# One tile of chunks ahead of a new unit's first row, GpSimd's table steps in earlier gaps, and more warming matmuls

## The chip, the cores and the metric

The kernel runs on the 8 cores of one Trainium2 chip. Each core computes its own 1,024 rows of the output, and no core talks to another. A time is in device microseconds (us), of the slowest core.

## The reference

One layer of a graph attention network over 8,192 nodes with 256 features, 8 heads of 32, and a dense 8,192 x 8,192 adjacency matrix with weights:

```
h    = relu(layernorm(x))
g    = (h @ W.T).reshape(n, 8, 32)
attn = s_src[:, None, :] + s_dst[None, :, :] + adj[:, :, None] * We[:, 0] + be
attn = where(adj > 0, attn, -inf)
attn = softmax(leaky_relu(attn, 0.2), axis=1)
out  = x + einsum('ijh,jhd->ihd', attn, g) + h @ Wr.T + br
```

`s_src` and `s_dst` are per node and head, from `g` with `a_src` and `a_dst`.

## The kernel before

The program has a prologue and a main part. The five engines run code of their own, and the order on each is written out by hand.

**Prologue**, a loop over the 64 tiles `t` of 128 nodes. SyncE (SP) loads `x` in 17 parts and the first units of the adjacency matrix (`load_raw`), and stores the weighted features of four tiles at a time (`store_table`). VectorE (DVE) takes the statistics of tiles some 18 ahead (`stat`, `aggregate`), reads each tile's projection (`rest`, L985), adds the residual for the first 8 tiles (`rs`, L989), and weighs pairs of tiles (`weigh`, L1011). GpSimd (POOL) turns the statistics of 8 tiles at a time into a scale and a shift (`root(g)`, four operations, L638 to L644; L640 is the power), adds `x` and the bias for the first 8 tiles (`with_residual`, L633, semaphore `xb_ready`), prepares the logits of 16 tiles at a time (`quarter`, `split`), and in between makes the tables of the first three units in four steps each (`tables(u, step)`: step 0 is L613, L615, L617; step 1 L621; step 2 L624; step 3 L627). ScalarE (ACT) normalises (`normal`, L776; for the first tile of each eight it waits for `root`) and moves the transpose (`flipped`, L783). TensorE (PE) transposes (`flip_x`, L1287) and projects (`project`, L1317; for the first 8 tiles also L1325, which waits until the residual of the tile ahead of it is read). PE may be at most five tiles ahead of what DVE has weighed. The table `TABLE_STEPS` says behind which tile of GpSimd's loop each table step stands; what stands behind it in the loop waits for it.

**Main part.** The nodes are worked through in 44 units of 4 or 6 tiles, for 256 output rows at a time. Unit `u` has 8 rows, one for each head `m`. A row is: PE adds the logits of head `m` onto the adjacency tile in PSUM (`row`, L1370), DVE forms the score with the table (`score`, L1045), ACT takes the exponential (L836). The chunks are PE's matmuls of the exponentials with the features (L1421) and for the denominators (L1418). Two units run interleaved: each (u, m) has a slot, and behind the row of each slot PE issues the chunks that are due, in the steady state three tiles of one kind. A tile is 4 heads. Before the first row of a new unit, PE waits until ACT has put the unit's adjacency tiles into PSUM (`inject`, L804), which waits for the last score of the unit two before it. Rows of one unit share a PSUM tile, so PE's row waits for DVE's score of the row before. While only unit 1 is running, PE issues four warming matmuls on zeros behind each of three rows (`keep_warm(WARM)`, L1343).

Of the kernel before, what the change touches and what calls it, by code (L numbers as in the profile page):

```python
# [12 lines left out]
P = 128  # L13
# [7 lines left out]
T = N // P  # L21
# [32 lines left out]
XPARTS = [(0, 2), (2, 4)] + [(t, t + 4) for t in range(4, T, 4)]  # L54
XFIRST = 9
ROOTS = [(0, 2), (2, 4), (4, 8)] + [(t, t + 8) for t in range(8, T, 8)]
TABLE_STEPS = {7: (0, 0), 9: (0, 1), 10: (0, 2), 12: (0, 3), 14: (1, 0), 17: (1, 1), 20: (1, 2), 23: (1, 3),
               28: (2, 0), 33: (2, 1), 39: (2, 2), 47: (2, 3)}
SEL_AT = 1
LATE = 48  # L60
EARLY_ROWS = {LATE + 3 + 2 * m: m for m in range(H - 1)}
WARM = 4
# [4 lines left out]
def slot(u, m):  # L67

    return 16 * (u // 2) + 2 * m + STEP * (u % 2)
# [6 lines left out]
def size_of(u):  # L76
    return SIZES[u // UB][u % UB]


def first_tile(u):  # L80
    return sum(SIZES[u // UB][:u % UB])


def stats_until(t):

    return min(T, 8 + 2 * (t + 1) if t < OT else t + 18)
# [50 lines left out]
def gat_layer(nc, x, adj_t, W, We, be, a_src, a_dst, br, W_t, Wr_t, out):  # L137
    ctx = ExitStack()
    with ctx:
        def sb(name, shape, dt=F32):  # L140
            return ctx.enter_context(nc.sbuf_tensor(name, shape, dt))
# [36 lines left out]
        zeros = sb("zeros", [P, 512], BF16)  # L178
# [99 lines left out]
        flip = [V[1][:, 2 * IB:4 * IB], V[1][:, 4 * IB:]]  # L278
# [140 lines left out]
        def _(sp):  # L419
            def load_x(n):  # L420
                lo, hi = XPARTS[n]
                sp.dma_start(xs[:, lo:hi, :], x[lo * P:hi * P, :].rearrange("(t p) c -> p t c", p=P))\
                  .then_inc(x_here[n], 16)
# [10 lines left out]
            def load_raw(u):  # L434
                ib, first, size = u // UB, first_tile(u), size_of(u)
                if u >= 2:
                    sp.wait_ge(tables_ready, u - 1)
                    sp.wait_ge(injected, u - 1)
                    if u >= 4:
                        sp.wait_ge(last_injected, u - 3)  # L440
                sp.dma_start(raw[:, u % 2, 0:size], adj_t[first * P:(first + size) * P, ib * IB:(ib + 1) * IB]
                             .rearrange("(n p) i -> p n i", p=P)).then_inc(adj_here[u % 2], 16)
# [17 lines left out]
            def store_rs():  # L460
                sp.wait_ge(rs_ready, OT)
                sp.dma_start(resid_dram.rearrange("(t p) c -> p t c", p=P), rs).then_inc(rs_stored, 16)
# [16 lines left out]
                    sp.dma_start(row_dram.rearrange("t h j -> (t h) j"), q_full[:, 0:P]).then_inc(quarter_stored, 16)  # L479

            load_raw(0)
            for n in range(5, XFIRST):
                load_x(n)
            for b in range(NB):
                if b == OT // BT:
                    store_rs()
                if b:
                    store_table(b - 1)
                    if XFIRST + b - 1 < len(XPARTS):
                        load_x(XFIRST + b - 1)  # L490
                if b == 1:
                    load_raw(1)
                if b == 4:
                    sp.wait_ge(rs_stored, 16)
                    first = first_tile(2) * P
                    sp.dma_start(third_adj.rearrange("p (n i) -> p n i", i=IB),
                                 adj_t[first:first + size_of(2) * P, 0:IB].rearrange("(n p) i -> p n i", p=P))\
                      .then_inc(third_here, 16)
                for g in range(2):
                    if b == (g + 1) * QT // BT + 3:  # L500
                        store_quarter(g)
                first = b - QT // BT - 3
                if first == 0:
                    sp.wait_ge(quarter_stored, 64)
                    sp.wait_ge(drow_ones, 1)
                    for k in range(HS_RING):
                        sp.wait_ge(hs_stored[k], 16)
                if 0 <= first < 3:

                    for j in range(STRIPS):  # L510
                        sp.dma_start(drow[j * HALF + first * H:j * HALF + (first + 1) * H, :, :]
                                     .rearrange("h b (q j) -> h (b q) j", j=P),
                                     split_dram[first, 0:OT].rearrange("q h j -> h q j")).then_inc(drow_here, 16)
                elif 3 <= first < 3 + SEL_RING:
                    sp.wait_ge(sel_ready, 2 * (first - 2))
                    load_sel(first - 3)
                    for n in range(PAIR_RING - 4):
                        if min(PAIRS[n][0], SEL_RING - 1) == first - 3:
                            load_pair(n)
                if b == 14:  # L520
                    load_raw(2)
# [67 lines left out]
        def _(gp):  # L589
# [102 lines left out]
            for t in range(T):  # L692
                for g, (lo, hi) in enumerate(ROOTS):
                    if g >= 3 and hi <= stats_until(t) and (t == 0 or hi > stats_until(t - 1)):
                        root(g)
                if 2 <= t + 2 < OT:
                    with_residual(t + 2)
                for g in range(NQ - 1):
                    if t == (g + 1) * QT:
                        quarter(g)  # L700
                    if g < 2 and t == (g + 1) * QT + 9:
                        split(g)
                if t in TABLE_STEPS:
                    tables(*TABLE_STEPS[t])
            quarter(NQ - 1)
            split(NQ - 2)
            split(NQ - 1)
# [572 lines left out]
        def _(pe):  # L1280
            mm = nc.tensor.matmul
# [58 lines left out]
            def keep_warm(n):  # L1340

                for _ in range(n):
                    mm(num_bank[:, :], zeros[:, 0:P], zeros[:, :], start=False, stop=False, skip_group_check=True)  # L1343
# [32 lines left out]
            for t in range(T):  # L1376
# [11 lines left out]
                if t in EARLY_ROWS:  # L1388
                    row(0, EARLY_ROWS[t])

            pe.wait_ge(weighted, T)
            clear([V[1][:, j * 2 * IB:(j + 1) * 2 * IB] for j in range(STRIPS)]).then_inc(v_clear, 1)
            clear([num_bank[:, :]])
# [6 lines left out]
               start=True, stop=True).then_inc(range_back, 1)  # L1400
# [38 lines left out]
            todo = list(CHUNKS)  # L1439
# [5 lines left out]
            for u, m in ORDER:  # L1445
                if u == 0:
                    continue
                row(u, m)
                if (u, m) == (1, 0):
                    pe.wait_ge(smax_spread, 1)  # L1450
                    turn_quarter(NQ - 2)
                    turn_quarter(NQ - 1)
                if (u, m) == (1, 3):
                    pe.wait_ge(quarter_kept, NQ)
                    clear([late_bank]).then_inc(late_clear, 1)
                if slot(u, m) < CHUNK_AT[0]:
                    keep_warm(WARM)
                chunks_until(slot(u, m))
                if slot(u, m) in TURNS:
                    turn_sums(*TURNS[slot(u, m)])  # L1460
                if slot(u, m) in WIPES:
                    n = WIPES[slot(u, m)]
                    pe.wait_ge(turn_read, 2 * n + 2)
                    clear([turned[n % 2]]).then_inc(turn_wiped, 1)
# [68 lines left out]
```

## Time and profile before

| | |
|---|---|
| median of 3 runs | 763.3 us (763.28 to 763.54) |
| the profiled execution | 764.0 us |
| its span, core 1 (the slowest) | 761.9 us |
| spans of the eight cores | 758.1 to 761.9 us |
| PE, DVE, ACT, POOL busy | 94%, 90%, 84%, 79% |
| mean granted TensorE clock, core 1 | 0.979 of full speed |

The span reaches from the first to the last instruction of a core; what lies around it is some 2 us. The prologue ends at about 118 us, and the rows of two interleaved units run steadily from about 142 us to 733 us.

### The profile page before, as it was taken

The page shows a single profiled execution, that of the slowest core. Times are in us where ns is not written, and L with a number is a line of the kernel's source. Part 1 is how long each engine was busy: PE and PEld are TensorE (multiplying, and loading weights), DVE is VectorE, ACT ScalarE, POOL GpSimd, SP SyncE. Part 2 cuts the span into 40 slices and gives each one's busy share as a digit, 9 for nine tenths or more (in the row PEclk, how much of TensorE's full clock was granted, in tenths as well). Part 3 has the DMA queues.
Part 4 walks back from the last instruction along what each step waited for, and adds up shares of the span by engine and source line. Part 5 has one row for each costly group of instructions (what it writes and reads, how often), then busy time and mean ns, then how long its engine had stood idle before and what let it go on. Part 6 is the DMA issues. An engine that isn't in the chain of part 4 may idle for free.

```text
span 761.9 us, 24419 instructions; the slowest of 8 cores (758.1 to 761.9 us)
## 1 busy us (share of the span) xinstructions
PE 718.5 (94%) x10739; PEld 324.0 (43%) x10739; DVE 685.6 (90%) x752; ACT 643.7 (84%) x586; POOL 604.1 (79%) x388
## 2 busy tenths in 40 slices
PE   7898797999999999899999999999999999999994
PEld 4676662343444344334444343343444433443442
DVE  4887477899999998999999989999999899999971
ACT  2465565999999998999999989999999989999970
POOL 5399732989889869899989779999987989998400
PEclk9999896999999999999999999999999999999997
DMA  6797665344344244254344344434424435434100
GB/s 176 196 273 201 170 182 152 81 117 133 98 128 135 86 124 125 86 165 126 101 129 118 98 121 118 127 120 131 119 87 130 124 95 145 130 90 130 46 17 19
DMA packets 103691, 94.27 MB, mean 124 GB/s; under 512 B 16024, under 2 KB 102808, under 8 KB 103576
## 3 DMA queue, kind: packets, MB, share of 16 engines
q1 hardware_dynamic: 102216, 91.83, 42.5%
q8 instruction: 87, 1.43, 0.8%
q10 hardware_dynamic: 1360, 0.79, 0.3%
q14 instruction: 28, 0.23, 0.1%
HBM read 81.03 MB, written 11.57 MB: 122 GB/s over the span
## 4 chain that ended last, share of the span: by engine, by line
DVE 65%; PE 16%; issue 7%; POOL 6%; ACT 3%; DMA 2%; DVEq 0%; ACTq 0%; POOLq 0%
DVE ps L1045 59%; PE den_bank L1418 4%; PE num_bank L1421 4%; DVE v L1133 3%; PE v L1370 2%; PE v L1317 2%; ACT ps L836 2%; DMA ps<-in_L_gnn_W_t_dram 1%; POOL ps L640 1%; DMA ps<-in_x_dram 1%; PE num_bank L1317 1%; PE v L1287 1%; POOL tbl L624 1%; POOL tbl L627 1%; POOL pen L615 1%
## 5 line engine op out<-in xcount | busy, mean ns | idle before, releaser
L1045 DVE SCALAR_TENSOR_TENSOR ps<-v,tbl 128x1536 f32<-128x1536 f32 (+1 forms) x355 | 575.9, 1686 | 13.2 <-PE v L1370 12.4
L836 ACT ACTIVATE ps<-ps,shift 128x1536 f32<-128x1536 f32 (+1 forms) x352 | 533.3, 1534 | 32.8 <-DVE ps L1045 12.0
L1421 PE MATMUL num_bank<-ps,table 128*32 128x256 f32 x4096 | 258.1, 384 | 0.0
L1418 PE MATMUL den_bank<-ps,table 128*1 128x256 f32 x4096 | 252.5, 378 | 0.0
L1421 PEld LDWEIGHTS num_bank<-ps,table 128*32 128x32 f32 x4096 | 115.8, 109 | 95.6 <-issue 37.2
L1370 PE MATMUL v<-drow,sel 27*128 27x256 bf16 x2048 | 140.6, 275 | 14.3 <-ACT v L804 10.0
L627 POOL TENSOR_TENSOR tbl<-tbl,pen 128x1536 f32<-128x1536 f32 (+1 forms) x44 | 149.4, 3396 | 3.3
L624 POOL TENSOR_TENSOR tbl<-pen,raw 128x1536 f32<-128x1536 f32 (+1 forms) x43 | 146.0, 3395 | 3.4
L1418 PEld LDWEIGHTS den_bank<-ps,table 128*1 128x1 f32 x4096 | 88.6, 83 | 112.6 <-issue 36.1
L1370 PEld LDWEIGHTS v<-drow,sel 27*128 27x128 bf16 x2048 | 41.0, 92 | 165.5 <-issue 100.2
L621 POOL TENSOR_SCALAR tbl<-raw 128x1536 f32<-128x1536 f32 (+1 forms) x43 | 62.1, 1443 | 34.4 <-DVE ps L1045 32.1
L613 POOL TENSOR_SCALAR pen<-raw 128x1536 f32<-128x1536 f32 (+1 forms) x43 | 61.4, 1428 | 7.2 <-POOL tbl L627 5.8
L615 POOL TENSOR_SCALAR pen<-pen 128x1536 f32<-128x1536 f32 (+1 forms) x44 | 63.5, 1442 | 3.6
L617 POOL TENSOR_SCALAR pen<-pen 128x1536 f32<-128x1536 f32 (+1 forms) x44 | 63.2, 1437 | 3.6
L1317 PE MATMUL v<-ps 128*128 128x280 f32 x184 | 53.4, 415 | 3.9 <-DVE stage L1011 3.1
L804 ACT ACTIVATE v<-raw 128x1024 f32<-128x1024 f32 (+2 forms) x44 | 44.3, 1006 | 10.2 <-DVE ps L1045 4.6
L783 ACT ACTIVATE ps<-v 128x256 f32<-128x256 f32 x64 | 24.4, 381 | 32.6 <-PE v L1287 32.3
L776 ACT ACTIVATE ps<-ps 128x256 f32<-128x256 f32 x64 | 37.8, 591 | 13.8 <-POOL ps L644 13.8
L1317 PEld LDWEIGHTS v<-ps 128*128 128x128 f32 x184 | 32.8, 198 | 10.3 <-issue 5.4
L1287 PE MATMUL v<-eye,ps 128*128 128x128 f32 x128 | 26.5, 291 | 8.5 <-ACT ps L776 7.3
L1133 DVE TENSOR_SCALAR v<-raw 128x512 f32<-128x512 f32 x42 | 29.2, 695 | 4.4
L715 POOL TENSOR_SCALAR inlo<-rsum 128x16 f32<-128x16 f32 x4 | 1.0, 255 | 38.8 <-DVE rsum L1149 38.6
(150 smaller groups left out, 282.4 us busy)
## 6 DMA issues: line engine op xcount, KB each, us to landing
table<-table_dram SPq DMA_DIRECT2D x128, 264.0 KB, 4.0
raw<-in_adj_dram SPq DMA_DIRECT2D x40, 768.0 KB, 5.7
ps<-in_x_dram SPq DMA_DIRECT2D x15, 512.0 KB, 9.0
table_dram<-stage SPq DMA_DIRECT2D x8, 528.0 KB, 5.0
table_dram<-table SPq DMA_DIRECT2D x8, 528.0 KB, 4.7
sel<-col_dram SPq DMA_DIRECT2D x256, 6.0 KB
raw<-in_adj_dram SPq DMA_DIRECT2D x4, 512.0 KB, 5.0
resid_dram<-ps SPq DMA_DIRECT2D x1, 1024.0 KB, 13.1
```

The lines of the kernel that those rows point to most:

```text
L613: gp.tensor_scalar(pens, here, NEAR, 0.0, ALU.min, ALU.max).then_inc(pen_step, 1)
L615: gp.tensor_scalar(pens, pens, BIG, 1.0 / NEAR, ALU.mult, ALU.mult).then_inc(pen_step, 1)
L617: gp.tensor_scalar(pens, pens, -BIG, 1.0, ALU.add, ALU.mult).then_inc(pen_step, 1)
L621: gp.tensor_scalar(up, here, -(1.0 + KAPPA), 0.0, ALU.mult, ALU.add).then_inc(pen_step, 1)
L624: gp.tensor_tensor(down, pens, here, ALU.add).then_inc(pen_step, 1)
L627: gp.tensor_tensor(up, up, pens, ALU.add).then_inc(tables_ready, 1)
L836: nc.scalar.activation(here, here, ACT.Exp, bias=shift[:, m:m + 1], scale=scales[m]).then_inc(p_ready, 1)
L1045: ins = v.scalar_tensor_tensor(ps[:, u % 2, m, lo:hi], V[u % 2][:, lo:hi], 0.0, tbl[:, u % TBL_RING, bass.ds(which[m], 1), lo:hi].rearrang ...
L1317: ins = mm(proj_bank(t)[:, 0:C + LG], hnT[:, t % 4, c, :], wall[:, c, 0:C + LG], start=(c == 0), stop=(c == CK - 1))
L1370: ins = mm(V[u % 2][:, a * IB:(a + 1) * IB], sel[rows, s, r, m, :], drow[rows, ib, :], start=False, stop=False, skip_group_check=True)
L1418: ins = mm(DEN[part][g * D:g * D + 1, :], table[:, s, j, C + m:C + m + 1], p, start=False, stop=False, skip_group_check=True)
L1421: ins = mm(NUM[part][g * D:(g + 1) * D, :], table[:, s, j, m * D:(m + 1) * D], p, start=False, stop=False, skip_group_check=True)
```

## The change

There are four edits. (1) The twelve table steps of GpSimd's loop stand behind earlier tiles. (2) So that unit 1's adjacency tiles are there for them, SP loads them right behind unit 0's, ahead of parts 5 to 8 of `x`, and no longer behind the first store. (3) Five matmuls on zeros stand behind the prologue's last projection, ahead of the wait for the last weighed tile, and the three rows of unit 1 are followed by eight warming matmuls and not four. (4) From unit 2 on, one tile of chunks (the next one due) is issued ahead of a unit's first row and no longer behind it.

```diff
-TABLE_STEPS = {7: (0, 0), 9: (0, 1), 10: (0, 2), 12: (0, 3), 14: (1, 0), 17: (1, 1), 20: (1, 2), 23: (1, 3),
-               28: (2, 0), 33: (2, 1), 39: (2, 2), 47: (2, 3)}
+TABLE_STEPS = {3: [(0, 0), (0, 1)], 4: [(0, 2)], 5: [(0, 3)], 6: [(1, 0)], 9: [(1, 1)], 11: [(1, 2)], 13: [(1, 3)],
+               18: [(2, 0)], 25: [(2, 1)], 31: [(2, 2)], 40: [(2, 3)]}
...
             load_raw(0)
+            load_raw(1)
             for n in range(5, XFIRST):
                 load_x(n)
...
-                if b == 1:
-                    load_raw(1)
...
-                if t in TABLE_STEPS:
-                    tables(*TABLE_STEPS[t])
+                for u, step in TABLE_STEPS.get(t, []):
+                    tables(u, step)
...
+            for _ in range(5):
+                mm(flip[(T - 1) % 2], zeros[:, 0:P], zeros[:, :], start=False, stop=False, skip_group_check=True)
             pe.wait_ge(weighted, T)
...
+                if m == 0 and u >= 2:
+                    chunk(*todo.pop(0)[1:])
                 row(u, m)
...
                 if slot(u, m) < CHUNK_AT[0]:
-                    keep_warm(WARM)
+                    keep_warm(2 * WARM)
```

On GpSimd, at the tiles 8 to 23 (L633 is `with_residual`, L638 to L644 a `root`, L613 to L627 the table steps), there stood:

```order
L638 TENSOR_SCALAR ps<-ps 128x8 [waits aggr_done]
L640 TENSOR_TENSOR ps<-ps,halves 128x8 [waits var_ready]
L642 TENSOR_TENSOR ps<-ps 128x8 [waits rstd_done]
L644 TENSOR_SCALAR ps<-ps 128x8 [waits rstd_done]
L633 TENSOR_TENSOR ps<-ps 128x256 [waits rs_ready,x_here2] x3
L638 TENSOR_SCALAR ps<-ps 128x8 [waits aggr_done]
L640 TENSOR_TENSOR ps<-ps,halves 128x8 [waits var_ready]
L642 TENSOR_TENSOR ps<-ps 128x8 [waits rstd_done]
L644 TENSOR_SCALAR ps<-ps 128x8 [waits rstd_done]
L613 TENSOR_SCALAR pen<-raw 128x1024 [waits adj_here0]
```

In the changed kernel, whose lines up to L1390 are numbered one lower, the same place holds, from the first `with_residual` behind the first of these roots on:

```order
L632 TENSOR_TENSOR ps<-ps 128x256 [waits rs_ready,x_here2]
L612 TENSOR_SCALAR pen<-raw 128x1024 [waits adj_here0]
L614 TENSOR_SCALAR pen<-pen 128x1024 [waits pen_step]
L616 TENSOR_SCALAR pen<-pen 128x1024 [waits pen_step]
L620 TENSOR_SCALAR tbl<-raw 128x1024
L632 TENSOR_TENSOR ps<-ps 128x256 [waits rs_ready,x_here2]
L623 TENSOR_TENSOR tbl<-pen,raw 128x1024 [waits pen_step]
L632 TENSOR_TENSOR ps<-ps 128x256 [waits rs_ready,x_here2]
L626 TENSOR_TENSOR tbl<-tbl,pen 128x1024 [waits pen_step]
L612 TENSOR_SCALAR pen<-raw 128x1536 [waits tables_ready,adj_here1]
L614 TENSOR_SCALAR pen<-pen 128x1536 [waits pen_step]
L616 TENSOR_SCALAR pen<-pen 128x1536 [waits pen_step]
```

The root of tiles 16 to 23 follows behind the last of these rows. So all of unit 0's table and step 0 of unit 1 have moved ahead of that root, and unit 0's steps now also stand between the three residual additions (tiles 5, 6 and 7).

On PE, where unit 2 begins (L1421 are chunks, L1370 rows; the row that waits for `injected` is the first of unit 2), there stood:

```order
L1421 MATMUL num_bank<-ps,table 32x256 [waits pair_here3]
L1421 MATMUL num_bank<-ps,table 32x256 x3
L1370 MATMUL v<-drow,sel 128x256 [waits sel_here2,last_injected,injected]
L1370 MATMUL v<-drow,sel 128x256 x5
L1421 MATMUL num_bank<-ps,table 32x256 x4
```

and now:

```order
L1422 MATMUL num_bank<-ps,table 32x256 [waits pair_here3]
L1422 MATMUL num_bank<-ps,table 32x256 x7
L1369 MATMUL v<-drow,sel 128x256 [waits sel_here2,last_injected,injected]
L1369 MATMUL v<-drow,sel 128x256 x5
L1422 MATMUL num_bank<-ps,table 32x256 [waits pair_here4]
```

Four matmuls, one tile, have moved from behind the row to ahead of it. The same happens at the start of each of the 42 units from unit 2 on.

## Rows read from the trace of the kernel before

**Rows 1.** The page's chain that ended last, by engine, whole span

```profile
DVE 65%; PE 16%; issue 7%; POOL 6%; ACT 3%; DMA 2%; DVEq 0%; ACTq 0%; POOLq 0%
```

**Rows 2.** Timeline, ACT (start, length in us; in brackets idle before, releaser)

```profile
40.55 0.59 ACT L776 ACTIVATE ps<-ps 128x256 f32<-128x256 f32 x1
...
51.45 0.59 ACT L776 ACTIVATE ps<-ps 128x256 f32<-128x256 f32 x1
...
65.38 0.60 ACT L776 ACTIVATE ps<-ps 128x256 f32<-128x256 f32 x1 [2.50 <-POOL ps L644]
...
78.81 0.60 ACT L776 ACTIVATE ps<-ps 128x256 f32<-128x256 f32 x1 [4.84 <-POOL ps L644]
```

**Rows 3.** Timeline, POOL, prologue

```profile
27.82 2.09 POOL L633 TENSOR_TENSOR ps<-ps 128x256 f32<-128x256 f32 x3
34.91 0.55 POOL L638 TENSOR_SCALAR ps<-ps 128x8 f32<-128x8 f32 x1 [4.99 <-DVE ps L921]
...
37.84 1.04 POOL L613 TENSOR_SCALAR pen<-raw 128x1024 f32<-128x1024 f32 x1
...
42.99 2.36 POOL L624 TENSOR_TENSOR tbl<-pen,raw 128x1024 f32<-128x1024 f32 x1
...
65.30 3.45 POOL L627 TENSOR_TENSOR tbl<-tbl,pen 128x1536 f32<-128x1536 f32 x1
...
71.61 1.47 POOL L613 TENSOR_SCALAR pen<-ps 128x1536 f32<-128x1536 f32 x1
```

**Rows 4.** Timeline, DVE: residual of tiles 6 and 7

```profile
31.13 0.41 DVE L989 TENSOR_TENSOR ps<-den_bank,ps 128x256 f32<-128x256 f32 x1
...
32.87 0.41 DVE L989 TENSOR_TENSOR ps<-den_bank,ps 128x256 f32<-128x256 f32 x1
```

**Rows 5.** Timeline, PE: projections of tiles 11, 30, 31, 38, 39 and 42

```profile
37.49 1.18 PE L1317 MATMUL v<-ps 128*128 128x280 f32 x4 [1.05 <-DVE stage L1011]
...
63.46 1.11 PE L1317 MATMUL num_bank<-ps 128*128 128x280 f32 x4
...
66.31 1.21 PE L1317 MATMUL v<-ps 128*128 128x280 f32 x4
...
74.74 1.11 PE L1317 MATMUL v<-ps 128*128 128x280 f32 x4
...
79.94 2.07 PE L1317 MATMUL v<-ps 128*128 128x280 f32 x4
...
86.05 1.11 PE L1317 MATMUL v<-ps 128*128 128x280 f32 x4
```

**Rows 6.** Windows: stretch, length, busy us (instructions) by engine, PEclk, DMA share, GB/s

```profile
79.50:85.20 5.70, 5.70 (x16) 4.32 (x17) 2.06 (x8) 2.96 (x10) 5.22 (x10) 0.50 0.85 203
...
119.70:127.30 7.60, 4.77 (x20) 1.73 (x17) 5.19 (x20) 4.06 (x4) 0.00 (x0) 0.50 0.69 189
127.30:136.40 9.10, 8.76 (x53) 2.29 (x57) 5.86 (x6) 9.10 (x9) 5.52 (x12) 0.50 0.51 115
```

**Rows 7.** DMA issues, first 60 us (KB each, us from issue to landing)

```profile
resid_dram<-ps SPq DMA_DIRECT2D x1, 1024.0 KB, 13.1
...
ps<-in_adj_dram SPq DMA_DIRECT2D x1, 768.0 KB, 10.5
```

**Rows 8.** Timeline, PE: behind the prologue, and warming matmuls of unit 1

```profile
118.36 0.82 PE L1347 MATMUL v<-zeros 128*128 128x512 bf16 x3 [2.36 <-DVE table L1011]
...
127.88 1.89 PE L1343 MATMUL num_bank<-zeros 128*128 128x512 bf16 x4
```

**Rows 9.** Timeline, steady state, behind the first row of unit 6

```profile
196.63 5.08 DVE L1045 SCALAR_TENSOR_TENSOR ps<-v,tbl 128x1536 f32<-128x1536 f32 x3
...
197.71 1.50 PE L1421 MATMUL num_bank<-ps,table 128*32 128x256 f32 x24
```

**Rows 10.** DVE's waits, 140 to 735 us (us in total, times, longest)

```profile
DVE ps L1045 <- PE v L1370: 5.9, 11, 0.9
```

**Rows 11.** PE's waits, 140 to 735 us

```profile
PE v L1370 <- ACT v L804: 10.0, 26, 0.9
```

## The prediction, made before the changed kernel was run

> **What bounds the kernel now.** I read the chain that ended last first: DVE carries 65% of it, PE 16%, and GpSimd 6%, all of GpSimd's share in the prologue [rows 1]. In the main part DVE forms scores nearly without a pause: between 140 and 735 us it waited for PE's rows 5.9 us in all, 11 times [rows 10]. So what PE does sooner there can give back those few us and no more. The prologue is the other place. ScalarE's timeline shows two long waits for GpSimd's root: 2.50 us for tile 32 and 4.84 us for tile 40 [rows 2]. On GpSimd both roots stood behind table steps, while it had waited idle for 4.99 us at 34.91, ahead of the root of tiles 16 to 23 [rows 3]. TensorE's projections tell the price. From tile to tile it takes 1.17 us where nothing is late (estimate from 1.11 us of matmuls and their gaps). Tile 31 came 2.85 us after tile 30 (63.46 to 66.31), so the first wait cost 1.7. Tile 39 came 5.20 after tile 38 (74.74 to 79.94), so the second cost 4.0. And the three tiles from 79.94 to 86.05 took 6.11 in place of 3.5, another 2.6 [rows 5], because the granted clock had fallen to 0.50, which is 1.2 GHz, behind that idle stretch [rows 6]. Together 8.3 us can be won.
>
> **The table steps, first part: the new cover is too short.** The steps of unit 0 now start behind the residual addition of tile 5. Three such additions took 2.09, 0.70 each, so GpSimd is free at 28.5. The gap that was idle up to 34.91 began at 29.9. Unit 0's first two steps took from 37.84 to 42.99, 5.15 us; the third 2.36 and a gap, 2.43; the fourth is the same operation on the same size, 2.43 [rows 3]. Between them stand the additions of tiles 6 and 7. Written out: two steps to 33.7, tile 6 to 34.4, third step to 36.8, tile 7 to 37.5, fourth step to 40.0. DVE read the residual of tile 6 at 31.13 and of tile 7 at 32.87 [rows 4]; now it gets them at 34.4 and 37.6, that is 4.7 us late. Everything on DVE queues behind this operation: the weighing, and with it PE, which may be only five tiles ahead, and the statistics of later roots. Can it be made up? PE waited for DVE's weighing at tile 11 (1.05 us) [rows 5], so DVE is the slowest of the loop here, and I let it regain 0.3. **Cost 4.4** (bounds 3.0 and 4.7).
>
> **The root of tiles 16 to 23.** Step 0 of unit 1 stands ahead of it: three operations of 1.47 and their gaps [rows 3], 4.7, to 44.7; then the root, some 2.8 (from 0.55, a power of 1.65 and two short ones; the row shows its start at 34.91 and the next operation at 37.84) [rows 3]: ready at 47.5. ScalarE took tile 16 at 40.55 [rows 2], with 4.4 that is 45.0, so the root is 2.5 us late. Where the same lateness stood before (tile 32) 0.8 of 2.5 was absorbed; here DVE, and not ScalarE, sets the pace, and absorbs more. **Cost 0.3** (0 to 1.7).
>
> **The root of tiles 24 to 31.** Behind it come the other three steps of unit 1, 1.5 and twice 3.5 (3.45 in rows 3), to 56.1, and the root to 58.9. ScalarE took tile 24 at 51.45 [rows 2], so it is due at 56.2: 2.7 late, less what is absorbed. **Cost 1.3** (0 to 1.9).
>
> **The roots of tiles 32 and 40.** The prologue now runs 6.0 us late. Step 0 of unit 2 waits for its adjacency tiles (`third_adj`), issued behind the store of tile 15 at about 54 us now (one operation, which landed 10.5 after its issue) [rows 7]. In the 15 us ahead of it the queues hold less than before, since unit 1's 768 KB are loaded at the start; I take 7.5, so it starts at about 61.5 and ends at 66.2, and the root is ready at 69.0. Tile 32 was due at 65.38 - 2.50 = 62.9 [rows 2], now at 68.9. That wait is gone: **gain 1.7**. Next the first split (2.9 from 68.7 to the operation at 71.61) and one short step, and the root of tile 40 is ready at about 76.2; tile 40 is due at 73.97 + 4.3 = 78.3 [rows 2]. That wait, and the slow clock behind it, are gone: **gain 4.0 + 2.6** [rows 5]. Late steps 2 and 3 of unit 2 have no one waiting close by.
>
> **A clock fall of its own.** While tile 6 is late PE stands idle for some 3.4 us (it waits for the residual before its second projection), about as long as ahead of 79.94, where the clock fell to 0.50 for the stretch of 5.70 us behind it [rows 6]. It then works at 1.2 GHz under a DVE that is late anyway. **Cost 0.8** (0 if it does not fall, 2.6 if as at tile 40). The Trainium skill ("TensorE: Matmul & The Clock Gate", what's actually happening) says that throttled is the default state and that activity releases it; by that rule a stall moved from tile 40 to tile 7 moves the slow stretch along with it. The trace agrees as far as the row of 79.50 to 85.20 shows. By the rule alone the clock's part of the gain would be nothing, and the sum 1.8 us worse.
>
> **Prologue: 4.4 + 0.3 + 1.3 - 1.7 - 4.0 - 2.6 + 0.8 = -1.5 us.** The load moved ahead of parts 5 to 8 of `x` delays them by under 3 us (768 KB at the rate of the DMA rows); the statistics that need them are then already held up by tile 6, so it costs nothing, and up to 1 if that cover is gone.
>
> **The warming matmuls.** The five lie in the 2.36 us that PE idled ahead of 118.36 [rows 8]: nothing on the path. They may keep the clock up, which had fallen at 119.7 and stayed at 0.50 until 136.4 [rows 6]. At 2.4 GHz the rows of unit 1 and the first chunks would be shorter by some 1.7 us in all. The other eight matmuls behind each of three rows: four took 1.89 at 1.2 GHz [rows 8], which just fits under a score; eight take 3.8 at that clock, and then the next row is up to 1.7 late, two times; at 2.4 GHz they take 1.8 and fit. Between 119.7 and 127.3 PE is idle for 2.8 of 7.6 us [rows 6], longer with a fast clock, so I expect a fall in many cores, with an earlier rise. **Gain 0.5** (gain 1.7 to loss 3.5).
>
> **The chunk ahead of the row.** 24 matmuls of three tiles take 1.50, so a tile 0.47 [rows 9]. PE's wait for ScalarE's injection was 10.0 in 26 waits, 0.38 each [rows 11], so the row comes only 0.1 to 0.3 later, and PE gets as much ahead. DVE's score ahead of it ends at 198.3 (196.63 and one third of 5.08), while the first row of unit 6 was done at 197.8, as chunks followed at 197.71 [rows 9]: 0.5 spare, which covers it. So nothing changes in the steady stretches. PE enters the three block ends and the tail with up to 0.47 more of a lead: 1.9 at most; at unit 2's first row, where DVE waited for PE, the chunk delays it, 0.5 lost. **Gain 1.0** (gain 2.0, bounded far above by the 5.9 of [rows 10]; loss 1.0).
>
> **Sum.** -1.5 - 0.5 - 1.0 = -3.0 us. The profiled execution took 764.0 with a span of 761.9 and is 0.7 above the median, so I forecast 761.0 for one like it and **760.3 us** for the median. Its own range is 758 to 762.
>
> **Rivals.**
> (a) The residual's lateness is made up, because PE and ScalarE are less tied to DVE than I think, and all 8.3 come back. For it speaks that tile 11's wait was the largest; against it that DVE itself waits for tiles 6 and 7 and has its full work behind. Then 763.3 - 8.3 + 1.5 (what is left of lateness) - 1.5 = 755.0. Chance 0.12.
> (b) No change: the eight warming matmuls run at 1.2 GHz throughout, 3.5 in place of the gain of 0.5. Then 760.3 + 4.0 = 764.3; with one of the two rows late, 762.5. Chance 0.20, as the clock stayed low from 119.7 to 136.4 although PE was busy 8.76 of the last 9.10 us [rows 6].
> (c) Slower: unit 2's adjacency lands late, and GpSimd stands in step 0 with the root of tile 32 behind it. Each us beyond 61.8 is a us on the path. If it lands 13.1 after its issue like the residual store [rows 7], at 67, it costs 5.2, and PE then idles as long as ahead of 79.94 and pays 2.6 for the clock: 760.3 + 7.8 = 768.1. It passes the old time from a landing at about 64.8. With the old 10.5 it lands at 64.5 and costs 2.7, 763.0. Chance 0.18.
> (d) The forecast: 0.50.
>
> Two runs of this kernel cannot be told apart below about 0.2%, 1.5 us. Faster by more than that: (d) and (a), 0.62. Within it: 0.20. Slower: 0.18. The range from 755.5 to 765.5 leaves out half of (a) and most of the far end of (c).
>
> **What would show it.** Right: GpSimd's table operations from 28.5 on without a gap, DVE waiting for GpSimd's L632 at tiles 6 and 7 by 3 and 3 us, the granted clock at 0.5 around 35 to 40 us, ScalarE waiting for the roots of tiles 16 and 24 and no longer for 32 and 40, the last tile weighed 1 to 2 us earlier than at 118.3. Wrong: no wait at tiles 6 and 7; a wait of GpSimd for a DMA ahead of unit 2's table; rows of unit 1 more than 3 us apart on DVE; PE's waits for ScalarE unchanged, or more waits of DVE for first rows.

## The result, and the profile after

The changed kernel took 762.2 us (median of 11 runs; 763.3 before, on the same chip). The ratio is 0.9981, with a 95% interval of 0.9973 to 0.9989, so 0.8 to 2.1 us were gained, 1.4 by the ratio, and 3.0 were forecast. The time lies in the range from 755.5 to 765.5, and 0.2 above the forecast's own range of 758 to 762. Times, ratios and medians leave out the slow state, in which cores of one die run longer at a lower granted clock, and so the table below leaves out cores 2 and 3 of e8. The forecast's gain and more was there to be had, as the experiments show, and most of it was lost at one wait.

The profiled execution took 761.6 us with a span of 759.6 on core 0. The chain that ended last, by engine, has less of GpSimd (compare [rows 1]) and more of DMA:

```profile
DVE 64%; PE 18%; issue 9%; ACT 3%; DMA 3%; POOL 2%; DVEq 0%; ACTq 0%; SPq 0%; POOLq 0%
```

ScalarE's timeline of core 0, for the first tiles that wait for a root: 16, 24 and 32. The wait of 4.84 for tile 40 in [rows 2] is gone:

```profile
49.09 0.60 ACT L775 ACTIVATE ps<-ps 128x256 f32<-128x256 f32 x1 [1.65 <-POOL ps L643]
...
60.28 0.60 ACT L775 ACTIVATE ps<-ps 128x256 f32<-128x256 f32 x1 [1.81 <-POOL ps L643]
...
72.50 0.60 ACT L775 ACTIVATE ps<-ps 128x256 f32<-128x256 f32 x1 [2.37 <-POOL ps L643]
```

DVE's timeline of core 0, the residuals of tiles 6 and 7 (in [rows 4] without a wait):

```profile
35.42 0.42 DVE L988 TENSOR_TENSOR ps<-den_bank,ps 128x256 f32<-128x256 f32 x1 [2.77 <-POOL ps L632]
...
38.40 0.42 DVE L988 TENSOR_TENSOR ps<-den_bank,ps 128x256 f32<-128x256 f32 x1 [0.21 <-POOL ps L632]
```

GpSimd's timeline of core 0. Its operations from 29.04 to 62.6 follow one another almost without a gap, where [rows 3] had 4.99 us idle; then comes a wait that was not there before, for unit 2's adjacency:

```profile
33.54 1.04 POOL L620 TENSOR_SCALAR tbl<-raw 128x1024 f32<-128x1024 f32 x1
34.66 0.72 POOL L632 TENSOR_TENSOR ps<-ps 128x256 f32<-128x256 f32 x1
...
45.75 0.52 POOL L637 TENSOR_SCALAR ps<-ps 128x8 f32<-128x8 f32 x1
...
65.31 1.47 POOL L612 TENSOR_SCALAR pen<-ps 128x1536 f32<-128x1536 f32 x1 [2.68 <-DMA ps<-in_adj_dram]
```

SyncE's timeline has the issue of that load at 56.06 on core 0; in the list of DMA issues (KB, us from issue to landing) it took 9.2 there, and 7.7 on core 2. In the profile of before it had been 10.5 on core 1 [rows 7] and 7.2 on core 4, the last line:

```profile
56.06 1.06 SPq L495 DMA_DIRECT2D ps<-in_adj_dram  x1
```

```profile
ps<-in_adj_dram SPq DMA_DIRECT2D x1, 768.0 KB, 9.2
```

```profile
ps<-in_adj_dram SPq DMA_DIRECT2D x1, 768.0 KB, 7.7
```

```profile
ps<-in_adj_dram SPq DMA_DIRECT2D x1, 768.0 KB, 7.2
```

Windows of core 0 (columns as in [rows 6]): the granted clock fell to 0.50 behind the stall at tile 6, and where it had stood at 0.50 from 119.7 to 136.4 it is now 0.98, then 0.83:

```profile
36.00:38.00 2.00, 2.00 (x6) 1.54 (x7) 0.71 (x4) 0.00 (x0) 2.00 (x2) 0.50 0.04 8
...
119.00:128.00 9.00, 5.76 (x38) 2.26 (x37) 6.66 (x28) 5.72 (x6) 0.07 (x1) 0.98 0.71 236
128.00:137.00 9.00, 8.31 (x70) 2.82 (x72) 6.28 (x6) 9.00 (x8) 6.72 (x13) 0.83 0.39 64
```

Waits from 140 to 735 us on core 0: PE's for the injection were 10.0 in 26 times [rows 11], DVE's for PE 5.9 [rows 10]:

```profile
PE v L1369 <- ACT v L803: 6.6, 22, 0.9
...
DVE ps L1044 <- PE v L1369: 5.4, 11, 1.4
```

**Where the time went, core by core.** Cores don't start alike: ScalarE's wait for the root of tile 8 ended at 25.6 to 30.2 us in the profiles of this study, whatever the kernel (27.3 before and 27.4 after, medians of the cores). I therefore cut each core's span at four marks: that wait's end, PE's first instruction behind the last weighed tile (118.36 in [rows 8]), DVE's first score behind it (124.39 on core 1 of before), the score of unit 2's first row (141.73 there), and the start of the last two scores. Medians of the cores, in us; e1 to e12 are the experiments of the next section:

| | to last weighed | to first score | to unit 2's first | to last scores |
|---|---|---|---|---|
| before | 90.44 (89.6 to 90.9) | 6.05 | 17.32 | 596.40 |
| after | 88.88 (88.1 to 90.4) | 5.08 | 17.71 | 594.87 |
| e1 tables alone | 91.00 (88.7 to 93.0) | 6.09 | 17.28 | 596.41 |
| e2 warming alone | 89.62 (87.9 to 90.9) | 5.09 | 17.28 | 596.42 |
| e8 five alone | 90.46 (89.0 to 90.8) | 5.09 | 17.28 | 596.43 |
| e3 chunk alone | 89.43 (87.7 to 89.9) | 6.18 | 17.71 | 595.01 |
| e4 residual first | 90.00 (88.1 to 90.9) | 5.09 | 17.71 | 594.97 |
| e5 third early | 88.09 (88.07 to 88.11) | 5.08 | 17.71 | 594.96 |
| e6 unit 2 late | 88.09 (88.1 to 88.7) | 5.08 | 17.72 | 594.93 |
| e9 unit 0 as in after | 88.15 (88.1 to 88.4) | 5.08 | 17.71 | 595.00 |
| e7 spread | 84.09 (84.05 to 84.10) | 5.09 | 17.71 | 594.96 |
| e10 casts late | 82.08 (82.0 to 82.4) | 5.08 | 17.71 | 595.00 |
| e11 chunk from 3 | 84.09 (84.07 to 84.12) | 5.09 | 17.30 | 595.12 |
| e12 both | 82.12 (81.7 to 82.2) | 5.08 | 17.30 | 595.13 |

The last three columns hold to some 0.1 us on nearly all cores, but for the way to the first score where the five matmuls are missing (before, e1 and e3: 5.1 to 6.9). The first column is less certain. Up to the last weighed tile e2, e8 and e3 run the code of before, and e1 that of after, so the differences within 90.44, 89.62, 90.46 and 89.43, and between 88.88 and 91.00, are those of one profiled execution from the next. In the median core of these two profiles the change gained 1.6 + 1.0 - 0.4 + 1.5 = 3.7 us. But the time is that of the slowest core, and on cores 0, 3, 5 and 7 the first stage took 89.3 to 90.4.

### The profile page after: what moved, and what is told of

Its sections match the earlier page's. It is cut to its first block, busy times and chain, and to the rows that moved or that the text cites. A ratio compares the mean times of both kernels' runs of the same rounds, so it can differ in the third digit from the quotient of the medians.

```text
span 759.6 us, 24453 instructions; the slowest of 8 cores (755.0 to 759.6 us)
## 1 busy us (share of the span) xinstructions
PE 716.6 (94%) x10756; PEld 323.9 (43%) x10756; DVE 686.5 (90%) x752; ACT 643.3 (85%) x586; POOL 604.4 (80%) x388
## 3 DMA queue, kind: packets, MB, share of 16 engines
q8 instruction: 86, 1.41, 0.8%
## 4 chain that ended last, share of the span: by engine, by line
DVE 64%; PE 18%; issue 9%; ACT 3%; DMA 3%; POOL 2%; DVEq 0%; ACTq 0%; SPq 0%; POOLq 0%
DVE ps L1044 57%; PE den_bank L1419 4%; PE num_bank L1422 4%; DVE v L1132 3%; PE v L1316 3%; PE v L1369 2%; ACT ps L835 2%; DMA ps<-in_L_gnn_W_t_dram 1%; DMA ps<-in_adj_dram 1%; PE v L1286 1%; PE num_bank L1316 1%; PE num_bank L1342 1%; DVE ps L916 1%; PE v L1436 1%; PE den_bank L1316 0%
## 5 line engine op out<-in xcount | busy, mean ns | idle before, releaser
L1419 PE MATMUL den_bank<-ps,table 128*1 128x256 f32 x4096 | 256.3, 378 | 0.0
L916 DVE BATCH_NORM_STATS2 ps<-ps 128x6 f32<-128x256 f32 x64 | 25.6, 415 | 7.1 <-DMA ps<-in_x_dram 7.1
```

Source lines behind the costliest of these rows:

```text
L1419: ins = mm(DEN[part][g * D:g * D + 1, :], table[:, s, j, C + m:C + m + 1], p, start=False, stop=False, skip_group_check=True)
```

## The experiments

**Each edit alone, on the kernel before.** The edits are those of the change: e1 is the first two together, e2 the third, e3 the fourth; e8 is the first half of the third edit: the five matmuls, and the warming left at `WARM`.

e1_tables: 

> The kernel before, with the table steps and the early load of unit 1's adjacency alone. Theory A (the prologue gave the change next to nothing on the cores that set the time, because unit 2's adjacency lands about 3 us later on one core of each pair and is waited for): ratio 0.998 to 1.000, and its profile shows GpSimd waiting for that DMA by 2.3 to 2.7 us on four cores and by about 1 on the other four, DVE waiting 2.8 us for GpSimd at tile 6, and ScalarE waiting 2 to 3 us for the root of tile 32 on the four. Theory B (the prologue gained the 1.5 us that were forecast, and what was lost was lost in the main part): ratio 0.998 and the first main score 1.5 us sooner behind the first root on every core.

e2_warm: 

> The kernel before, with the five matmuls behind the last projection and eight warming matmuls in place of four. Theory A (up to the score of unit 2's first row ScalarE's exponentials set the pace, so a faster TensorE helps only the chain from the last weighed tile to the first score): the first score comes 0.9 to 1.0 us sooner, the time from it to the score of unit 2's first row stays at 17.3, ratio 0.9985 to 0.999. Theory B (TensorE sets the pace there): 1.7 us sooner in all, of which at least 0.7 behind the first score, ratio 0.998. Theory C (eight at 1.2 GHz delay two rows): no gain, ratio 1.000 or above.

e8_five: 

> The kernel before, with the five matmuls on zeros behind the last projection and nothing else. Theory A (they alone keep the clock at 2.4 GHz over the chain from the last weighed tile to the first score): the first score comes 0.9 us sooner behind the last weighed tile as with the eight, ratio 0.999. Theory B (the eight behind the rows of unit 1 are needed as well): under 0.3 us, ratio 1.000, the granted clock at 0.5 from about 119 us on.

e3_chunk: 

> The kernel before, with the one tile of chunks ahead of each new unit's first row alone. Theory A: 1.1 to 1.5 us are gained between the score of unit 2's first row and the last score, all of it at block ends and at units' first rows (TensorE's waits for the injection fall from 10.0 to 6.6 us in all), and 0.4 us are lost at unit 2's first row; ratio 0.9985. Theory B (the gain behind the first score came from the warming): less than 0.3 us gained from the first score to the last, ratio 1.000.

Ratios to the kernel before, measured together on one chip: tables 1.0007 (0.9996 to 1.0017), warming 0.9976 (0.9966 to 0.9986), five 0.9981 (0.9972 to 0.9991), chunk 0.9989 (0.9979 to 0.9999).

The tables, in effect, gave nothing: theory A or a little worse. GpSimd waited for unit 2's adjacency by 2.6 to 4.3 on six of eight cores, not four. On three of these the clock fell as well. Core 2 and core 5 had nearly the same wait (4.19 and 4.26). PE's timeline and a row of windows tell them apart (core 2 first, then core 5):

```profile
73.72 1.20 PE L1316 MATMUL v<-ps 128*128 128x280 f32 x4
74.97 1.11 PE L1316 MATMUL v<-ps 128*128 128x280 f32 x4
```

```profile
72.00:78.00 6.00, 4.56 (x23) 3.67 (x24) 2.66 (x11) 4.57 (x13) 5.29 (x11) 1.00 0.83 173
```

```profile
72.48 2.04 PE L1316 MATMUL v<-ps 128*128 128x280 f32 x4
74.74 1.79 PE L1316 MATMUL v<-ps 128*128 128x280 f32 x4
```

```profile
72.00:78.00 6.00, 5.79 (x22) 4.36 (x23) 2.32 (x10) 3.67 (x12) 5.46 (x8) 0.72 0.73 140
```

The two projections shown are 1.5 us longer on core 5, and the stage was 1.7 longer (92.98 against 91.25). This is rival (c) with its clock, at 1.7 in place of 2.6.

The warming is theory A by its stages, if a little better by its ratio: 0.97 gained from the last weighed tile to the first score, and nothing behind it. Five matmuls do the whole of it; the eight in place of four change no stage. In e8 the clock fell again behind the first score, and the stretch to unit 2's first row was 17.28 as in e2. The two windows, e8 and then e2, both core 0:

```profile
125.00:132.00 7.00, 5.89 (x30) 1.57 (x35) 4.92 (x6) 7.00 (x8) 3.30 (x10) 0.52 0.42 109
```

```profile
125.00:132.00 7.00, 6.01 (x50) 2.25 (x51) 5.63 (x5) 7.00 (x8) 3.76 (x11) 1.00 0.62 174
```

The fourth busy figure is ScalarE's: 7.00 of 7.00 in both. It takes exponentials without a pause, and the chunks ahead of unit 2's first row wait for them, at either clock.

The chunk is theory A: 1.39 gained behind unit 2's first row and 0.4 lost ahead of it, 1.0 in all; PE's wait for the injection fell to 6.7. DVE's scores of e3, set beside those of before, gain 0.55, 0.42 and 0.41 at the three ends of a block of 256 rows (near 290, 438 and 600 us), and in the steady stretches nothing.

**What the clock is worth at tile 40.** In the prologue of before, ScalarE waits 4.8 us for the root of tile 40 on every core, but the clock does not fall behind it on every core. Of the 30 cores that ran this code (before, e2, e8, e3), the clock stayed at 1.00 on three, and their first stage took 87.7 to 88.0; on the others it fell, and the stage took 89.0 to 90.9. Windows of e3, core 4 (87.97), then core 7 (89.41):

```profile
76.00:82.00 6.00, 3.58 (x18) 2.88 (x19) 1.95 (x8) 3.88 (x11) 5.44 (x11) 1.00 0.94 270
```

```profile
78.00:84.00 6.00, 3.64 (x13) 2.71 (x14) 1.36 (x5) 3.20 (x9) 5.45 (x11) 0.81 0.84 251
```

With the new tables and no late landing the stage is 88.09 on every core (e5, below). So by themselves the moved tables gain nothing over before where its clock held: what they take away at tiles 32 and 40 they pay at tiles 6 and 7. What is gained is the clock's fall at tile 40, which no longer comes.

**What holds the prologue: variants of the changed kernel.** The lines of `TABLE_STEPS` are cut; the steps that are not shown stand as in the change, but for e7, which has the whole table.

```diff
 # e4: unit 0's steps behind the three residual additions
-TABLE_STEPS = {3: [(0, 0), (0, 1)], 4: [(0, 2)], 5: [(0, 3)], 6: [(1, 0)],
+TABLE_STEPS = {5: [(0, 0), (0, 1), (0, 2), (0, 3)], 6: [(1, 0)],
...
 # e5: unit 2's adjacency one store earlier
-                if b == 4:
+                if b == 3:
...
 # e6: unit 2's steps where GpSimd was idle
-               18: [(2, 0)], 25: [(2, 1)], 31: [(2, 2)], 40: [(2, 3)]}
+               50: [(2, 0)], 52: [(2, 1)], 54: [(2, 2)], 56: [(2, 3)]}
...
 # e7: all steps spread
+TABLE_STEPS = {5: [(0, 0), (0, 1)], 8: [(0, 2)], 9: [(0, 3)], 11: [(1, 0)], 17: [(1, 1)], 18: [(1, 2)],
+               26: [(1, 3)], 50: [(2, 0)], 52: [(2, 1)], 54: [(2, 2)], 56: [(2, 3)]}
```

e4_resid_first: 

> The changed kernel, with unit 0's four table steps behind the residual additions of tiles 5, 6 and 7 and not between them. Theory A (the residual's lateness costs the prologue its whole length, as the forecast put it): DVE's waits at tiles 6 and 7 are gone, 2 to 3 us come back there, but the root of tiles 16 to 23 still has the same steps ahead of it, so ScalarE waits for it 3 us longer and the first score comes within 1 us of that of the changed kernel; ratio to the kernel before 0.997 to 0.999. Theory B (the stall at tile 6 costs more than its length, since TensorE's clock falls behind it): first score 1.5 to 3 us sooner than in the changed kernel, ratio 0.995.

e5_third_early: 

> The changed kernel, with unit 2's adjacency loaded one store earlier. Theory A (its late landing on one core of each pair sets the time): GpSimd's wait for the DMA is gone on all eight cores, ScalarE's wait for the root of tile 32 is under 0.8 us, the first score of cores 0, 3, 5 and 7 comes 2 to 2.7 us sooner and that of the others 0.5 to 1, ratio to the kernel before 0.995 to 0.996. Theory B (the earlier load takes bandwidth from the stores and x parts, whose lateness takes the place of the wait): the first score moves by less than 0.7 us, ratio 0.998.

e6_unit2_late: 

> The changed kernel, with unit 2's four table steps behind tiles 50 to 56, where GpSimd stood idle. Theory A (the wait for unit 2's adjacency and the steps ahead of the roots of tiles 32 to 48 are what is left on the path there): no wait of ScalarE for a root from tile 32 on, first score 2.5 us sooner on the late cores and 1 on the others, ratio to the kernel before 0.995. Theory B (those waits are made up before tile 64, since DVE sets the pace of the loop): first score moves by less than 0.7 us, ratio 0.998.

e7_spread: 

> The changed kernel, with all table steps spread so that neither a residual addition nor a root stands behind more than two of them: unit 0's behind tiles 5, 8 and 9, unit 1's behind 11, 17, 18 and 26, unit 2's behind 50 to 56. Theory A (each wait for GpSimd costs the path nearly its length): the 8.3 us that the two roots cost in the kernel before come back, less about 1 us, with the 2.4 of the warming and the chunk on top; 753 to 755 us, ratio 0.987 to 0.989. Theory B (DVE's own work sets the prologue, and most of the waits are absorbed): 757 to 759 us, ratio 0.992 to 0.994.

Ratios to the kernel before: e4 0.9985 (0.9971 to 0.9999), e5 0.9947 (0.9931 to 0.9964), e6 0.9944 (0.9931 to 0.9958), e7 0.9886 (0.9868 to 0.9903).

Theory A holds in e5 and e6, by two ways that have in common that GpSimd no longer waits: all cores of e5 need 88.07 to 88.11 us up to the last weighed tile. The sizes were put too high: 1.2 to 2.4 us came back on cores 0, 3, 5 and 7 and up to 0.35 on the others. The load itself was no faster (6.7 to 10.5 us on the eight cores of e5); it only began early enough, some 5 us sooner. GpSimd's timeline of core 0 of e5 has no wait where the changed kernel had 2.68:

```profile
60.41 0.37 POOL L665 TENSOR_TENSOR q_step<-q_beta 128x112 f32<-128x112 f32 x1
60.87 1.47 POOL L612 TENSOR_SCALAR pen<-ps 128x1536 f32<-128x1536 f32 x1
```

With 88.09 as the base, the changed kernel's cores follow one line: base + (GpSimd's wait for the DMA - 1.06), and the base where the wait is shorter.

| core | 0 | 1 | 2 | 3 | 4 | 5 | 6 | 7 |
|---|---|---|---|---|---|---|---|---|
| wait for the DMA | 2.68 | 0.87 | 1.20 | 3.44 | 1.27 | 2.30 | 1.41 | 3.00 |
| the line | 89.71 | 88.09 | 88.23 | 90.47 | 88.30 | 89.33 | 88.44 | 90.03 |
| measured | 89.73 | 88.07 | 88.21 | 90.43 | 88.29 | 89.31 | 88.45 | 90.03 |

So about 1 us of the wait is slack, and every us beyond it is on the path. The line was drawn from these eight cores, but it also gives all eight of e4 (waits of 0.43 to 3.78) to 0.08 us, and five of e1 to 0.4; the three cores of e1 whose clock fell stand 1.7 above it.

In e4 the stalls at tiles 6 and 7 are gone and ScalarE waits 3.85 and 2.47 for the roots of tiles 16 and 24 in place of 1.65 and 1.81 (core 0):

```profile
46.97 0.60 ACT L774 ACTIVATE ps<-ps 128x256 f32<-128x256 f32 x1 [3.85 <-POOL ps L642]
...
58.18 0.60 ACT L774 ACTIVATE ps<-ps 128x256 f32<-128x256 f32 x1 [2.47 <-POOL ps L642]
```

On that core, whose wait for the DMA was 0.43, the stage took 88.13, the same as in e5. Theory A again: taking away the residual's lateness in this way gives nothing. But the roots are not all that e4 changes. DVE has four casts in this stage, behind tiles 5, 7, 9 and 11, and where GpSimd is in its table steps they take longer (more on this below). The last three, core 0 of e4:

```profile
34.25 2.53 DVE L1024 CAST sel<-step_pick 128x1024 bf16<-128x1024 f32 x1
...
39.51 1.64 DVE L1024 CAST sel<-step_pick 128x1024 bf16<-128x1024 f32 x1
...
42.99 1.59 DVE L1024 CAST sel<-step_pick 128x1024 bf16<-128x1024 f32 x1
```

The four took 6.9 us there, 4.5 in e5 and 4.7 in e7. Over the stage DVE was busy for 71.7 us in e4, 69.4 in e5 and 69.3 in e7.

e7 takes away all three kinds of lateness, and 4.0 more come back. Its ratio lies in theory A's range; the stage gave back 6.35 of the 8.3, not 7.3.

**The residual by itself, the casts, and unit 2's first row: variants of e7.** The table's lines are cut as above.

```diff
 # e9, on e7: unit 0's steps as in the change
-TABLE_STEPS = {5: [(0, 0), (0, 1)], 8: [(0, 2)], 9: [(0, 3)], 11: [(1, 0)],
+TABLE_STEPS = {3: [(0, 0), (0, 1)], 4: [(0, 2)], 5: [(0, 3)], 11: [(1, 0)],
...
 # e10, on e7: the last two of DVE's six casts at tiles 39 and 41
-                if t >= SEL_AT and (t - SEL_AT) % 2 == 0 and (t - SEL_AT) // 2 < 2 * SEL_RING:
+                if t >= SEL_AT and (t - SEL_AT) % 2 == 0 and (t - SEL_AT) // 2 < 4:
                     fill_sel(*divmod((t - SEL_AT) // 2, 2))
+                if t in (39, 41):
+                    fill_sel(2, (t - 39) // 2)
...
 # e11, on e7
-                if m == 0 and u >= 2:
+                if m == 0 and u >= 3:
```

e9_unit0_early: 

> The kernel with all steps spread (e7_spread), but unit 0's four steps where the change puts them, between the residual additions of tiles 5, 6 and 7; unit 1's step 0 stays behind the root of tiles 16 to 23. Theory A (the late residual costs its length by itself, 4.4 in the forecast): from the first root to the last weighed tile 87.5 to 88.5 us instead of 84.1, ratio 0.993. Theory B (what costs is GpSimd's whole work ahead of the roots of tiles 16 and 24, which is the same as in e7_spread; DVE and TensorE make the late residual good before tile 16): 84.1 to 85.0, ratio 0.989. Theory C (half and half): 86.

e10_casts_late: 

> The kernel with all steps spread, and two of DVE's six casts (1,024 elements to bf16, each 0.66 us where GpSimd is idle, but 1.95 and 0.92 at tiles 9 and 11 in e7_spread, where GpSimd is in its table steps) moved behind tiles 39 and 41, where GpSimd is idle. Theory A (the casts wait for GpSimd's instruction to end, and DVE sets the pace there): both take 0.66, and the time from the first root to the last weighed tile falls by 1.0 to 1.5 from 84.1; ratio to e7_spread 0.998. Theory B (the lengthening is of these casts themselves and not of GpSimd's doing, or it is absorbed): they stay long, or the stage stays at 84.1.

e11_chunk_from3: 

> The kernel with all steps spread, and the tile of chunks ahead of a unit's first row from unit 3 on and not from unit 2 on. Theory A (the 0.43 us lost up to the score of unit 2's first row come from the chunk ahead of that row alone): from the first score to that score 17.28 instead of 17.71, the rest of the main part as with the chunk (594.9 to 595.0); 0.4 us in all. Theory B (the lead is only handed on): 17.28, and 595.4 for the rest; nothing in all.

e12_both: 

> The two edits e10 and e11 on top of the kernel with all steps spread. If both theories A hold: 753.8 to 754.5 us, ratio to the kernel before 0.9865 to 0.987, 1.5 to 2.0 us under e7_spread. If neither does: the 755.8 of e7_spread.

Ratios to the kernel before: e9 0.9939 (0.9925 to 0.9952), e10 0.9859 (0.9841 to 0.9877), e11 0.9885 (0.9870 to 0.9900), e12 0.9861 (0.9846 to 0.9876).

e9 is theory A: the residual alone costs 88.15 - 84.09 = 4.06 us (of which 0.4 is DVE's busy time, 69.66 against 69.25, mostly the casts'). No root is waited for in e9: GpSimd itself waits 3.16 for DVE's statistics ahead of the root of tiles 24 to 31, since DVE is that late:

```profile
32.92 0.42 DVE L987 TENSOR_TENSOR ps<-den_bank,ps 128x256 f32<-128x256 f32 x1 [2.77 <-POOL ps L631]
```

```profile
49.23 0.20 POOL L636 TENSOR_SCALAR ps<-ps 128x8 f32<-128x8 f32 x1 [3.16 <-DVE ps L919]
```

Beside e5, which has the late residual and the late roots, this shows that the two don't add: 88.15 with the residual alone, 88.09 with both. What late roots alone would cost is not shown. e4 has them and 88.13, but of its 4.04 us over e7 DVE's longer busy time is 2.5, nearly all of it the casts', and no run has the late roots without either the late residual or such long casts.

e10 follows from a row of e7: DVE's cast for the selection matrices on core 4, which takes 0.66 where GpSimd is idle. First DVE, then GpSimd at the same time, then DVE's two moved casts in e10 (core 0):

```profile
39.61 1.95 DVE L1024 CAST sel<-step_pick 128x1024 bf16<-128x1024 f32 x1
```

```profile
38.66 2.36 POOL L622 TENSOR_TENSOR tbl<-pen,raw 128x1024 f32<-128x1024 f32 x1
41.09 2.68 POOL L625 TENSOR_TENSOR tbl<-tbl,pen 128x1024 f32<-128x1024 f32 x1
```

```profile
75.45 0.66 DVE L1024 CAST sel<-step_pick 128x1024 bf16<-128x1024 f32 x1
79.25 0.66 DVE L1024 CAST sel<-step_pick 128x1024 bf16<-128x1024 f32 x1
```

The cast ended at 41.56, 0.54 behind the end of GpSimd's operation at 41.02. e10 is theory A: the two casts take 0.66 each, and the stage fell by 2.01, more than expected. Moving them took 1.95 + 0.92 of DVE's time out of tiles 9 to 11. But tiles 39 and 41 lie in the same stage, so the casts' own 1.32 is still in it: DVE's busy time over the stage fell by 1.55, from 69.25 to 67.70 us, which is what the casts had been lengthened by, and the other 0.5 is time in which DVE waited. What a cast left in its place but not lengthened would give was not tried.

e11 falls between its two theories: 0.41 came back ahead of unit 2's first row and 0.16 was lost behind it, 0.25 in all, which the timing can't tell from nothing. e12 gives no more than e10. Either takes 1.4% off the kernel before, with medians of 754.1 (e12) and 754.0 us (e10); by the ratios they stand some 9 us below the changed kernel.

## Why the prediction was wrong, step by step

- **The landing of unit 2's adjacency: the step that failed.** The text took one value, 7.5 after the issue, "so it starts at about 61.5". The load took 7.4 to 9.9 on the eight cores of the changed kernel (8.2 to 10.7 in e1), and the time is that of the slowest core. No emptier queue is to be seen in that: on the eight cores of before it had taken 7.2 to 10.6. On cores 0, 3, 5 and 7 GpSimd started at 64.0 to 65.3, and the "gain 1.7" of tile 32 became a wait of 2.0 to 3.1 on ScalarE. Its price is 1.2 to 2.4 us on these cores by the line above, and none to 0.35 on the other four. e5 takes only this away, e6 unit 2's steps ahead of the roots with it, and they stand at 0.9947 and 0.9944, at medians of 759.6 and 760.1 us. [Rows 7] had 10.5 for the same load on core 1 of before, and the forecast used that only for rival (c). That rival in its middle form, 763.0 with a landing 10.5 after issue, is nearest to what came by its mechanism; 762.5, of rival (b), is nearer by the number alone. With the clock's fall (c) came too, but in e1.
- **The residual of tiles 6 and 7: right.** Cost 4.4 forecast, 4.06 measured alone (e9). DVE waited 2.77 and 0.2 to 1.2, not 3 and 3: the lateness of tile 7 was that of tile 6 handed on.
- **The roots of tiles 16 and 24: waits right, price wrong.** ScalarE waited 1.65 and 1.81, as forecast in kind; but 0.3 + 1.3 were added to the 4.4, and beside the late residual they cost nothing (e5 against e9).
- **The clock's fall at tile 7: came, cost nothing.** 0.8 was forecast. In e5 cores 1 and 7 show a clock of 1.00 from 32 to 40 us and core 5 0.57, and their stages are 88.09, 88.08 and 88.08. PE waited for a late DVE at either clock. The Trainium skill ("TensorE: Matmul & The Clock Gate", what's actually happening) has throttled as the default state that activity releases. The trace agrees that the stall at tile 6 brought a slow stretch with it, on seven of eight cores of the changed kernel; that this would eat the clock's part of the gain, the sum's 1.8, the runs do not bear out, since the slow stretch lay where nobody waited for PE. The clock's part is the whole gain of the moved tables.
- **The roots of tiles 32 and 40: the waits were priced too high, and the costs too.** Where the clock held, before needed 87.7 to 88.0 (e2, e3) and e7, in which ScalarE waits for no root from tile 16 on, 84.09: the two waits and what else e7 changes are worth 3.7 to 3.9, and 5.7 were put. The clock's fall is worth 1.0 to 3.2 over these three cores, 2.6 were put, and it is not on every core. Against the 90.44 of before, e7 gives 6.35 of the 8.3, 2.0 too few, while the costs (6.8 forecast, 4.0 measured) are 2.8 too high. So the prologue without the late landing came out at 90.44 - 88.09 = 2.35 gained, against 1.5 forecast, and at 1.3 with 89.43, the lowest median of the same code. That the sum is near is in part luck: two errors that cancel.
- **The warming: size wrong, mechanism half right.** 0.5 forecast, 0.97 measured, all in the chain to the first score. The 1.7 that a fast clock would save over unit 1's rows was never there, since ScalarE's exponentials set that stretch. Rival (b) had as its condition that the eight matmuls run at 1.2 GHz throughout. In e2 and the changed kernel they did not, so its 3.5 stays untried; e8 shows only that with four of them a slow clock costs nothing there.
- **The chunk: right.** 1.0 forecast; in e3 1.39 gained less 0.39 lost, 1.0. The gain is at the three block ends and the loss at unit 2's first row (0.5 forecast), as put. By [rows 9] a tile is 0.50, a third of 1.50, and not 0.47; nothing rests on it.
- **The load moved ahead of `x`: sum wrong, cost not seen.** At the 203 GB/s of [rows 6] the 768 KB take 3.9 us, not under 3. Up to the mark at tile 8 no delay shows (27.3 before, 27.4 after), and behind it e7, which has the same load, is the faster by 6.35.
- **Rival (a)**, all made up, is refuted by e9.

In the sum: -2.35 up to the last weighed tile, -0.97 for the warming and -1.1 for the chunk give -4.4 (-3.4 if the prologue gave 1.3), and e5 shows 4.1 by its ratio of 0.9947. The landing takes back 1.2 to 2.4 on the late cores of this profile, and from the 4.4 there remain 2.0 to 3.2. The measured interval, 0.8 to 2.1, only touches that. What is left between the two is not settled. GpSimd's wait reached 4.26 in e1 and 3.78 in e4, 3.2 and 2.7 us by the line, and such waits in the timed executions would close it; but the profile is one execution, and in the timed ones the slowest may also be a core that starts late and is served late, or one whose clock falls behind the wait, as on three cores of e1.

## What to carry to other kernels

When eight cores each draw a DMA's time anew and the slowest sets the result, put a transfer on the path at its slow end, and give it slack by issuing it a step earlier: here one line was worth 2 to 3 us. Look for the spread over all cores of the profile before, not at the slowest core alone: here it was there to be read. Costs of several late pieces along one loop need not add: try each alone and both together, and compare the busy time of the engine that sets the pace, as one edit can change it too. Compare cores of one kernel whose clock fell with cores whose clock held: it prices the clock without a further run. Before costing a clock or an engine, ask who is busy without a pause in that stretch, as ScalarE was behind the first score.

## What the hardware showed that was not expected

DVE's cast of 1,024 elements from float32 to bf16, in SBUF at both ends, took 0.66 us with GpSimd idle and 0.7 to 2.5 when it started inside one of GpSimd's table operations; on core 4 of e7 it ended 0.54 behind the end of that operation (39.61 to 41.56, GpSimd to 41.02). GpSimd's next operation then took 2.68, and 2.36 in e10, where no cast stands beside it. DVE's weighing (L1009 in e7), from PSUM and with one input in SBUF, kept its 0.41. The Trainium skill ("SBUF — State Buffer", who interferes with whom) says that a cast in a mode that uses two ports and a GpSimd instruction take the shared pair of ports in turns, each for its whole length, and that other operations of DVE with one input in SBUF don't contend. These rows agree, and e10 gives the price in this kernel: 2.0 us for two casts moved out of the way, 1.55 of it their lengthening.

The load of unit 2's adjacency, 768 KB, took 6.7 to 11.6 us over the cores and kernels of this study; in each of the profiles of the changed kernel, e1, e4 and e5 the fastest and the slowest core were 2.5 to 3.8 us apart.
